# Second interaction layer of a recommender tower: broadcast transfers laid out over other partitions, in three pieces a step

### What is the reference?

```python
e = jnp.stack([tbl_0[ids[:, 0]], ..., tbl_38[ids[:, 38]]], axis=1)       # 1024, 39, 16
z0 = jnp.einsum('bid,bjd->bdij', x0, x0).reshape(B, D, 39 * 39)
cur0 = jax.nn.relu(jnp.einsum('bdk,kl->bld', z0, W0))                    # 128 maps
next_h, direct0 = jnp.split(cur0, 2, axis=1)                             # 64 and 64
z1 = jnp.einsum('bid,bjd->bdij', x0, next_h).reshape(B, D, 39 * 64)
cur1 = jax.nn.relu(jnp.einsum('bdk,kl->bld', z1, W1))
z = jnp.sum(jnp.concatenate([direct0, cur1], axis=1), axis=-1)
h = jnp.maximum(jnp.concatenate([z, dense_ctx], axis=1) @ W_top1 + b_top1, 0.0)
h = jnp.maximum(h @ W_top2 + b_top2, 0.0)
y = h @ W_top3
```

### What does the change do?

The first field of a chunk goes to partitions 32 to 95, and the second to partitions 0 to 31 and 96 to 127. A step thus has three spread transfers, of 64, 32 and 32 partitions, where it had two of 64; the count that VectorE waits for follows. The weights of the second layer are laid out on the host to match. Apart from that, the row store of a tile is issued three events later in SyncE's list.

```diff
--- before.py
+++ after.py
@@ -40,9 +40,12 @@
 PART = DIM - DT
 
 
+
 CH1 = -(-FIELDS // 2)
 FPAD = 2 * CH1
 HALF = CH1 - 1
+QUARTER = P // 4
+SPREADS = ((QUARTER, NEXT, 0), (0, QUARTER, 1), (P - QUARTER, QUARTER, 1))
 
 
 LOW_AT = 64
@@ -74,7 +77,7 @@
 LOW_LEAD = 1
 LOW_LAG = 2
 SPREAD_LEAD = 6
-STORE_LAG = 0
+STORE_LAG = 3
 RELU_LAG = 3
 SUM_LAG = RELU_LAG + 3
 
@@ -371,13 +374,13 @@
                     wait_read(sp, was, i)
                 if opens(e) and tile == 0:
                     sp.wait_ge(x_stored[0], 16)
-                for h in range(2):
-                    if h and closes(e) and tile + 1 < TILES:
+                for at, n, h in SPREADS:
+                    if at == P - QUARTER and closes(e) and tile + 1 < TILES:
 
                         sp.wait_ge(x_stored[(tile + 1) % RING], 16 * ((tile + 1) // RING + 1) + i * 16)
                     src = x_dram[tile % RING, h, c:c + PAIR, :]
-                    sp.dma_start(products[h * NEXT:h * NEXT + NEXT, prod(e), :].rearrange("p (n c) -> p n c", n=PAIR),
-                                 src.partition_broadcast(NEXT)).then_inc(spread[prod(e)], 16)
+                    sp.dma_start(products[at:at + n, prod(e), :].rearrange("p (n c) -> p n c", n=PAIR),
+                                 src.partition_broadcast(n)).then_inc(spread[prod(e)], 16)
 
             def store_x(e, i):
                 tile = events[e][1]
@@ -491,7 +494,7 @@
                 if opens(e):
                     dve.wait_ge(hid_ready, tile + 1 + i * QUARTERS)
                 uses = sum(k in LAYER1 and prod(x) == prod(e) for x, (k, _, _) in enumerate(events[:e + 1]))
-                dve.wait_ge(spread[prod(e)], 32 * uses + i * (32 * a_block["steps1"] // NPROD))
+                dve.wait_ge(spread[prod(e)], 48 * uses + i * (48 * a_block["steps1"] // NPROD))
                 to = products[:, prod(e), :].rearrange("p (a b) -> p a b", a=PAIR)
                 dve.tensor_tensor(to, to, hid[:, tile % 2:tile % 2 + 1, :].to_broadcast([P, PAIR, COLS]),
                                   ALU.mult).then_inc(multiplied, 1)
@@ -833,8 +836,10 @@
     w0 = np.asarray(inputs["L0_rec_W0"])
     w1 = np.asarray(inputs["L0_rec_W1"])
     a, b = weight_rows()
-    w1_at = (np.arange(CH1)[None, :] + CH1 * (np.arange(P)[:, None] // NEXT)) * NEXT + np.arange(P)[:, None] % NEXT
-    w1_at[NEXT:, HALF] = w1_at[:NEXT, HALF]
+    p = np.arange(P)[:, None]
+    field = np.arange(CH1)[None, :] + CH1 * (np.abs(2 * p + 1 - P) > NEXT)
+    field[field >= FIELDS] = HALF
+    w1_at = field * NEXT + p % NEXT
     t1 = np.asarray(inputs["W_top1"])
     top1 = np.zeros((P, 2, TOP1), t1.dtype)
     top1[:, 0] = t1[NEXT:NEXT + MAPS]
```

### What did one profiled run look like?

How to read it: one execution, slowest core, us unless ns; L and a number is a source line. 1 busy time by engine, 2 the same in 40 slices (tenths; PEclk the granted TensorE clock), 3 DMA queues, 4 the chain that set the end, 5 groups by cost and what they waited for, 6 DMA issues and landing times.

```text
span 852.6 us, 8821 instructions
## 1 busy us (share of the span) xinstructions
PE 789.4 (93%) x2546; PEld 443.2 (52%) x2546; DVE 627.0 (74%) x512; ACT 356.5 (42%) x539; POOL 512.4 (60%) x400
## 2 busy tenths in 40 slices
PE   1038999999999999999999999999999999999997
PEld 1025555555555555555555555555655556555554
DVE  3026788877587788887887787877887878876674
ACT  0025444444544434444544444554544445444421
POOL 6767705776677756877567767777567773333210
PEclk9999999999999999999999999999999999999999
DMA  6009999999899998999999999999989988999992
GB/s 195 7 10 225 231 241 244 246 232 216 203 224 233 225 216 200 228 228 226 219 215 228 228 223 208 230 231 218 241 201 230 242 202 208 235 229 209 228 217 49
DMA packets 65805, 177.38 MB, mean 208 GB/s; under 512 B 17422, under 2 KB 22798, under 8 KB 65655
## 3 DMA queue, kind: packets, MB, share of 16 engines
q1 hardware_dynamic: 55799, 174.55, 89.1%
q0 software_dynamic: 9984, 2.58, 2.9%
HBM read 174.43 MB, written 2.63 MB: 208 GB/s over the span
## 4 chain that ended last, share of the span: by engine, by line
PE 82%; POOL 10%; issue 5%; DMA 1%; ACT 1%; DVE 1%; POOLq 0%; DVEq 0%; ACTq 0%
PE psum L756 55%; PE psum L766 9%; POOL rows L424 7%; PE psum L738 6%; PE psum L773 5%; POOL zl L429 2%; PE psum L713 2%; PE psum L731 2%; PE psum L789 2%; PE psum L721 1%; DMA rows<-tbl_dram,ids_now 1%; PE psum L781 1%; PE psum L685 0%; ACT zh L611 0%; ACT squares L610 0%
## 5 line engine op out<-in xcount | busy, mean ns | idle before, releaser
L756 PE MATMUL psum<-products,w 128*128 128x512 f32 x1216 | 552.6, 593 | 2.1 <-DVE products L496 2.1
L496 DVE TENSOR_TENSOR products<-products,psum 128x1024 f32<-128x1024 f32 x320 | 379.6, 1218 | 62.9 <-DMA products<-x_dram 56.9
L424 POOL DMA_INDIRECT rows<-tbl_dram,ids_now x312 | 311.2, 997 | 121.1 <-issue 93.6
L756 PEld LDWEIGHTS psum<-products,w 128*128 128x128 f32 x1216 | 230.6, 190 | 229.5 <-issue 201.2
L429 POOL TENSOR_TENSOR zl<-squares,zh 128x1024 fp32r<-128x1024 f32 x84 | 201.0, 2394 | 178.6 <-ACT zh L611 173.8
L610 ACT ACTIVATE squares<-psum 128x1024 f32<-128x1024 f32 (+1 forms) x128 | 117.3, 917 | 86.9 <-PE psum L738 86.5
L611 ACT ACTIVATE zh<-psum 128x1024 fp32r<-128x1024 f32 (+1 forms) x128 | 117.1, 915 | 0.0
L738 PE MATMUL psum<-xsel,sel 104*128 104x512 f32 (+1 forms) x224 | 111.5, 568 | 1.9 <-DVE xsel L486 1.9
L513 DVE TENSOR_TENSOR zh<-products,zh 64x512 fp32r<-64x512 f32 x32 | 67.2, 2098 | 60.3 <-ACT zh L617 60.0
L635 ACT ACTIVATE maps<-psum 128x512 f32<-128x512 f32 x32 | 19.1, 597 | 179.7 <-PE psum L756 169.4
L766 PE MATMUL psum<-zh,w0h 128*128 128x512 f32 x192 | 81.8, 426 | 0.2 <-ACT zh L611 0.2
(11 more groups left out here) (48 smaller groups left out, 338.0 us busy)
## 6 DMA issues: line engine op xcount, KB each, us to landing
products<-x_dram SPq DMA_DIRECT2D x640, 256.0 KB, 7.4
rows<-tbl_dram,ids_now POOLq DMA_INDIRECT x312
x_dram<-xrows SPq DMA_DIRECT2D x32, 80.0 KB
w<-w_dram SPq DMA_DIRECT2D x1, 1280.0 KB, 9.3
top<-top_dram SPq DMA_DIRECT2D x2, 512.0 KB, 10.5
squares<-w0a_dram SPq DMA_DIRECT2D x1, 448.0 KB, 3.2
products<-w0b_dram SPq DMA_DIRECT2D x1, 448.0 KB, 4.1
maps<-sel_dram SPq DMA_DIRECT2D x1, 364.0 KB
```

What stands on the lines that cost most here:

```text
L424: pool.indirect_dma_start(rows[:, f * DIM:(f + 1) * DIM], None, tables[f], bass.IndirectOffsetOnAxis(ap=ids_now[:, f:f + 1], axis=0)).then ...
L496: dve.tensor_tensor(to, to, hid[:, tile % 2:tile % 2 + 1, :].to_broadcast([P, PAIR, COLS]), ALU.mult).then_inc(multiplied, 1)
L756: ins = pe.matmul(acc[tile % 2], w1[:, c + n, :], products[:, prod(e), n * COLS:(n + 1) * COLS], start=(opens(e) and n == 0), stop=(closes ...
```

### How fast was the old version?

| what | value |
|---|---|
| median of three runs (lowest to highest) | 854.36 us (853.32 to 854.65) |
| the profiled execution: its own time, and its span | 854.4 us, 852.6 us |
| TensorE (PE) busy, share of the span | 789.4 us, 93% |
| VectorE (DVE), GpSimd (POOL), ScalarE (ACT) busy | 627.0, 512.4, 356.5 us |
| DMA traffic over the span | 177.38 MB, mean 208 GB/s |
| spread transfers, size, median from issue to landing | 640, 256 KB, 7.4 us |
| two row stores in mid span, start | 426.19 us, 449.00 us |
| the four product matmul records of one step, in the chain of waits | 1.72 us |
| chain that ended last: TensorE, GpSimd, issue | 82%, 10%, 5% |

### What was expected?

The prediction took TensorE to bound the kernel wherever the change acts. It removed 0 us in steady state and 0.9 us in the first tile: 854.4 - 0.9 = 853.5 us, range 850.0 to 855.6 us.

### Did it help?

About level: a run takes 0.32% less time than it did.

The changed kernel takes 852.34 us (median of 13 runs, 850.71 to 853.95), the kernel before 854.71 us in the same series (853.32 to 856.64). The ratio is 0.9968, with a 95% interval of 0.9959 to 0.9977: about 2.4 to 2.7 us, or 0.3%, faster. The profiled execution of the changed kernel took 852.34 us, with a span of 850.5 us.

A forecast was written before the change was run, and what follows sets the result against it.

The forecast's parts named there:

- steady state gives 0 us: Steady-state tiles: VectorE's shorter waits lie off TensorE's path, so 0 us is removed.
- the transfers would land sooner and VectorE would wait less: Spreads: other partitions may land them sooner than 7.6 us, shortening VectorE's 56.9 us of waits.
- three issues a step still fit: Transfer queue: 30 spreads a tile at 0.53 us are about 16 us of a tile of roughly 23 us.
- The way to 859 us: Rival: longer queue work delays the spreads by 0.1 to 0.2 us in each of 32 tiles; chance of slower 0.10.
- 0.9 us in the first tile: First tile, where VectorE and TensorE start together: gain estimated up to 2 us, taken as 0.9 us.
- no change: Outcome within 0.2% of the kernel before: chance 0.60, against 0.30 for faster.
- a way to 849 us: Rival: small TensorE gaps hidden in its modelled ends come from late products, a real gain; chance of faster 0.30.

### Why was the prediction right in its direction and wrong about where?

**Main cause.** The change makes the kernel 2.4 us faster because gathers and broadcast transfers (spreads) land sooner in the first two blocks, where their lateness reached TensorE. Later it never did: from tile 7 to tile 31 the kernel takes 583.58 us before and after. Late gathers cost 1.62 us at tile 7. Late spreads cost 0.8 to 2.5 us in the first block in four profiles of kernels with the old transfers and the old store place, and an estimated 0.6 to 2.0 us in the kernel before, by the medians below. The numbers from one profile each (a tile counts from one first activation of ScalarE on the hidden maps to the next; GpSimd's stand is a wait between two gathers to which the profile gives no cause; the layout alone means the new partitions and three transfers with the store at its old place):

| stretch | before | with the change | layout alone | later store alone | three pieces on the old partitions, later store |
|---|---|---|---|---|---|
| tiles 0 to 3, us | 65.25 | 63.55 | 63.54 | 63.55 | 64.99 |
| tile 6 to 7, us | 24.95 | 23.33 | 23.64 | 23.33 | 23.32 |
| spread, issue to landing, median, us | 7.4 | 4.8 to 5.0 | 5.0 to 5.4 | 6.6 | 6.0 to 6.2 |
| the same between 90 and 136 us, in the first block | 10.5 | 4.7 | 5.7 | 5.9 | 5.8 |
| GpSimd's stand between gathers, us | 7.4 | 4.0 | 6.7 | 5.4 | 4.4 |
| VectorE's wait for the gathers, us | 8.8 | 3.4 | 7.5 | 5.7 | 4.2 |
| whole kernel, ratio | 1 | 0.9968 | 0.997 | 0.9973 | 0.9972 |

**The loss at tile 7: 1.62 us.** GpSimd stops before its 114th gather, the fourth from last of a block's 39. In the kernel before it stood 7.4 us there, the last rows landed late, and VectorE's wait for them grew to 8.8 us. With 5.7 us or less nothing is lost; with 7.5 us it is 0.31 us, with 8.8 us 1.62 us. When four gathers were left out of the first block, so that the 114th no longer fell there, tile 7 took 23.33 us with the old transfers, and a tile twelve further on, which now had the 227th gather at that place, lost 1.83 us. That shows the cause. The way to TensorE has two branches, as VectorE waits for the gathers and copies the rows (lays them out), and GpSimd waits for that copy: with VectorE's wait moved two events later the tile still took 24.50 us, and with GpSimd's own wait for the laid-out rows moved it took 24.02 us.

**The loss in the first block.** There the DMA engines of the kernel before run at a share of 1.05, and its spreads land after 10.5 us at the median, where it is 7.6 us between 400 and 470 us. Tiles 2 and 3, from the first activation of tile 1 to that of tile 3, take 44.80 us where nothing is lost. Five profiles have the old transfers and the old store place. The one of the kernel before lost nothing there; of the four others, each with one edit to the gathers or to a wait, three lost 0.8 to 1.0 us and one, with GpSimd's wait for the laid-out rows moved, 2.5 us. In that last one, where GpSimd comes to the moved wait only after 107 us, the spreads landed after 13.0 us, and TensorE stood in waits for products at full clock, 0.63 us between 90 and 100 us and 0.73 us between 120 and 124 us. The change, its layout alone, its later store alone and the three pieces on the old partitions had spreads landing after 4.7 to 5.9 us and lost nothing in tiles 2 and 3.

**The granted clock.** The 1.70 us by which the two profiles differ in tiles 0 to 3 lie in the first tile, and are not late spreads. TensorE stood 2.12 us for its first product before and 2.11 us after. Behind that wait its clock was granted at half (1.2 GHz) from about 71.2 to 74.6 us in the profile of before (the window from 70 to 75 us reads 0.66), and eight product matmuls took 5.37 us; in the profile of after the clock stayed full, and they took 3.67 us. The three profiles that lost 0.8 to 1.0 us in tiles 2 and 3 met the same half clock, and so did the three pieces on the old partitions, whose tiles 0 to 3 took 64.99 us instead of 63.55 us for that reason.

The gain is not the clock. Executions with a mean clock of 0.998, which is what such a stretch of half clock leaves in the profiles, have medians of 855.37 us (26 of the kernel before) and 853.17 us (14 of the change and its three variants above); with a mean of 1.0 they are 855.66 us (6) and 852.05 us (11). Those with means of 0.968 to 0.972 are left out, as the two profiles of that kind show half clock already before the first product. The gain is thus 2.2 us with that stretch and 3.6 us without. Less the 1.62 us at tile 7, that leaves an estimated 0.6 and 2.0 us for the first block. The half clock was also met less often with the change, in 14 of 25 such executions against 26 of 32; by the 1.1 us between its two medians that is worth 0.3 us, an estimate.

**Point by point.**

- That TensorE bounds the kernel, and that steady state gives 0 us, was right: 24 tiles didn't move.
- That the transfers would land sooner and VectorE would wait less was right: 7.4 to 5.0 us, and 56.9 to 20.3 us of waits.
- That three issues a step still fit was right: 0.49 us each, and no tile became longer. The way to 859 us wasn't taken.
- The step that failed is where the sum put its gain: 0.9 us in the first tile, where VectorE and TensorE start together, and 0 us everywhere else, as VectorE's waits lie off the path. TensorE's wait for its first product stayed at 2.1 us, so nothing came off there. It came off at tile 7 (1.62 us), by the gathers, which the sum left out, and in tiles 2 and 3, where late products do reach TensorE (0 to 2.5 us in the profiles with the old transfers and store place).
- The forecast of 853.5 us leaned to "no change"; the kernel became 0.3% faster. The measured 852.34 us lies in the range of 850.0 to 855.6 us, but the forecast is that near by luck: its 0.9 us stood for something that did not happen.
- The sign was on the page. In the chain of before GpSimd has 10% of the span, or 85 us, but the gathers at the start fill only the first 54 us, with the waits between them. The chain thus ran through GpSimd again later: from 149 to 230 us, up to tile 7. The window from 200 to 300 us shows TensorE busy for 98.91 us and not 100.
- That late products might hide small gaps in TensorE was priced at 5 us, as a way to 849 us. Such gaps exist, but only in the first block, and the largest loss seen there is 2.5 us.

**Either half of the change is enough.** The layout alone and the later store alone have ratios of 0.997 and 0.9973, within the interval of the whole change (0.9959 to 0.9977). The table reads as a shortage against a slack that either half covers. What the place does is visible apart from the time: with three pieces and the later store, between 400 and 500 us the old partitions show a DMA share of 1.00 at 226 GB/s and the new ones 0.85 at 220 GB/s, and the 256 KB transfer lands after 6.0 and 4.8 us. By the Trainium skill, page "SBUF — State Buffer", section "Door 1: The DMA port swizzle (why `[64,N]` ≈ `[32,N]`)", partitions 0 to 63 reach only half of the 16 ports of SBUF, and bit 6 of the partition number picks the other half. By that formula partitions 32 to 95 reach all; the trace agrees in direction, at 4.8 against 6.0 us.

**What stays open.** How often an execution of the kernel before loses time to late spreads in the first block wasn't measured: its one profile lost nothing there, four more with its transfers and store place did. So this part of the gain is argued from those profiles and from the medians, where the part at tile 7 is shown by leaving gathers out. No run has three pieces on the old partitions with the old store, so whether the layout helps by its place or by its pieces is not shown. Why GpSimd stops at just those gathers is not shown either, nor what sets how long: with the layout alone the spreads landed after 5.0 to 5.4 us, but the stand was 6.7 us.

### What carries over to other kernels?

A stall that lies off the path in steady state can lie on it in the first block, before the buffers have built up a lead: read the start and the first pass of a loop by themselves, tile by tile, before writing 0 us for it. If one engine's share of the chain is larger than the stretch you know it from, find out where the rest is. When two edits each remove a shortage against the same slack, test each alone; their gains do not add.

### What did the runs show of the hardware?

In every profile with 312 gathers, GpSimd's two longest stands between gathers (waits to which the profile gives no cause) came before the 114th and the 227th, 113 apart: 7.4 and 4.2 us before, 4.0 and 2.4 us with the change, 5.4 and 8.9 us with the gathers packed earlier. With four gathers of the first block left out, the stand before the 227th (7.6 us) came four places later in its block, before the 36th gather instead of the 32nd. The stands are thus tied to the count of gathers and not to a place in the program. The Trainium skill, page "DMA: Bandwidth & Descriptors", section "SWDGE vs HWDGE vs iDMA", says that GpSimd writes the descriptors of its transfers into rings, which the DMA engines drain. A full ring would look like this; no run here shows a ring. Where such a stand falls ahead of work that TensorE needs, it is dear: packing the gathers six events earlier made the kernel 1.5% slower.
